# Layer 0: a step without matmuls behind each convolution part, the layer norm a step later, four row differences on VectorE, one convolution step moved

## What was changed

In the convolution each of the three parts gets a seventh step, in which TensorE has no matmul and ScalarE and VectorE read the part's banks out. In `*_ahead` a step is put between the group norm and the layer norm. The row differences of `va` for rows 17 to 33 (`lower`) leave GpSimd's `pool_join` and are made by VectorE in `dve_join`. Of the two convolution steps ahead of the last project step one moves behind it, and the weave with the scan takes the convolution at 16 steps per scan in place of 12.

```diff
--- before.py
+++ after.py
@@ -672,18 +672,21 @@
         yield
         yield
         yield from self.gn.dve(dve, b, xn, [(f"x_in{b % 2}", b, 2), ("prep0", "all")])
+        yield
         yield from self.dve_layer(dve, b)
 
     def pe_ahead(self, pe, b):
         yield
         yield
         yield from self.gn.pe(pe, b)
+        yield
         yield from self.pe_layer(pe, b)
 
     def act_ahead(self, act, b):
         yield
         yield
         yield from self.gn.act(act, b)
+        yield
         yield from self.act_layer(act, b)
 
     def pe_layer(self, pe, b):
@@ -865,7 +868,8 @@
         ig, fg, g2 = self.gb
         ps = B("gates", b)
         act.wait_ge(*S("store", "decay", b - 1))
-        act.wait_ge(*S("parts", b - 1, "lower"))
+        act.wait_ge(*S("parts", b - 1, "last"))
+        act.wait_ge(*S("lower", b - 1))
         act.wait_ge(*S("gate_pe", b, "in"))
         for h in range(2):
             act.activation(ig[:, H(h)], ps[64 * h:64 * h + 12, :], ACT.Copy).then_inc(*S.mark("gate_act", b, "in", 2 * h))
@@ -971,6 +975,7 @@
         pool.wait_ge(*S("qt_pe", b - 1, 1, 2))
         pool.wait_ge(*S("ln_dve", b, 1, "n", 1))
         pool.wait_ge(*S("laid_pe", b - 1, 1, 2))
+        pool.wait_ge(*S("parts", b - 1, "last"))
         pool.memset(self.gs, 0.0).then_inc(*S.mark("zero", "gates", b))
         yield from skip(8)
         for n in range(2):
@@ -1316,6 +1321,13 @@
             dve.wait_ge(*S("join_pe", b, "down", n))
             dve.wait_ge(*S("zero", "pad", b))
             dve.tensor_tensor(inner, r16(B("down", b, n)[:, :]), r16(sl[:, n, :]), AL.add).then_inc(*S.mark("join_dve", b, "y", n))
+            if n == 2:
+                va = self.va[b % 2]
+                for q, (i, j, op) in enumerate(((0, 2, AL.subtract), (1, 2, AL.add), (2, 1, AL.subtract), (3, 1, AL.subtract))):
+                    if q == 0:
+                        dve.wait_ge(*S("join_dve", b, "y", 2))
+                    t = dve.tensor_tensor(va[:, q, 17:34, :], self.ya[:, 17:34, i:i + 31:2], self.ya[:, 17:34, j:j + 31:2], op)
+                t.then_inc(*S.mark("lower", b))
             run(some(self.filter, 4 if n == 2 else 2))
 
     def act_join(self, act, b):
@@ -1339,7 +1351,7 @@
         pool.wait_ge(*S("laid_pe", b, 1, 2))
         pool.memset(ya, 0.0)
         pool.memset(yb, 0.0).then_inc(*S.mark("zero", "pad", b))
-        for key, r0, r1 in (("upper", 0, 17), ("last", 0, 34), ("lower", 17, 34)):
+        for key, r0, r1 in (("upper", 0, 17), ("last", 0, 34)):
             if key == "last":
                 pool.wait_ge(*S("conv_pe", b - 1, 2))
                 pool.wait_ge(*S("halo", b, 1))
@@ -1350,9 +1362,7 @@
                     r, y = slice(64 * h, 64 * h + 64), yb[64 * h:64 * h + 64, 16 - 16 * h:50 - 16 * h, :]
                     t = pool.tensor_tensor(vb[r, n % 2], y[:, :, i:i + 31:2], y[:, :, j:j + 31:2], op)
             else:
-                pool.wait_ge(*S("join_dve", b, "y", 0 if key == "upper" else 2))
-                if key == "lower":
-                    pool.wait_ge(*S("parts", b, "last"))
+                pool.wait_ge(*S("join_dve", b, "y", 0))
                 for q, (i, j, op) in enumerate(parts):
                     t = pool.tensor_tensor(va[:, q, r0:r1, :], ya[:, r0:r1, i:i + 31:2], ya[:, r0:r1, j:j + 31:2], op)
             t.then_inc(*S.mark("parts", b, key))
@@ -1371,7 +1381,8 @@
         both = [slice(0, 64), slice(64, 128)]
         flat = lambda v: v.rearrange("p r n -> p (r n)")
         pe.wait_ge(*S("prep0", "u", 1, 3))
-        pe.wait_ge(*S("parts", b, "lower"))
+        pe.wait_ge(*S("parts", b, "last"))
+        pe.wait_ge(*S("lower", b))
         for n in range(3):
             banks = []
             for q, by in enumerate(("first", "y")):
@@ -1417,13 +1430,14 @@
             dve.tensor_tensor(y[:, 1, :], y[:, 1, :], two[:, 256:512], AL.subtract).then_inc(*S.mark("conv_dve", b, n, "y"))
             dve.wait_ge(*S("conv_dve", b, n, "y"))
             dve.bn_stats(self.stats[:, n, b, :], self.yo[:, n, :]).then_inc(*S.mark("conv_dve", b, n))
+            yield
 
     def sp_conv(self, sp, b):
         S, dst = self.S, self.dram["y"][b]
-        yield from skip(12)
+        yield from skip(13)
         sp.wait_ge(*S("conv_dve", b, 1, "y"))
         sp.dma_start(dst[0:128, :].rearrange("c (h n) -> c h n", h=2), self.yo[:, 0:2, :]).then_inc(*S.landed(f"y_top{b % 2}", b))
-        yield from skip(6)
+        yield from skip(7)
         sp.wait_ge(*S("conv_dve", b, 2, "y"))
         for h in range(2):
             sp.dma_start(dst[128:192, H(h)], self.yo[64 * h:64 * h + 64, 2, :]).then_inc(*S.landed(f"y_out{b % 2}", b, h))
@@ -1448,9 +1462,10 @@
             run(some(g, 4))
             p = project(b)
             run(some(p, 8))
-            run(some(g, 2))
+            run(some(g, 1))
             run(p)
-            weave((scan(b), 24), (g, 12))
+            run(some(g, 1))
+            weave((scan(b), 24), (g, 16))
             if b + 1 < NB:
                 weave((norm(b, 1), 8), (enter(b + 1, 0), 3))
             else:
@@ -1475,8 +1490,8 @@
 
     def pool(self, e, NB):
         self.pool_setup(e)
-        self.stages(NB, lambda b: skip(12), lambda b, part: skip(3), lambda b: self.pool_project(e, b), lambda b: self.pool_chunks(e, b),
-                    lambda b, part: skip(8), lambda b: self.pool_join(e, b), lambda b: skip(18))
+        self.stages(NB, lambda b: skip(13), lambda b, part: skip(3), lambda b: self.pool_project(e, b), lambda b: self.pool_chunks(e, b),
+                    lambda b, part: skip(8), lambda b: self.pool_join(e, b), lambda b: skip(21))
 
     def sp(self, e, NB):
         self.sp_setup(e)
```

## The program it belongs to

```python
seq = x.reshape(bsz, c, hh * ww).transpose(0, 2, 1)
# _vil_block
h = _layernorm(seq, ln_w, ln_b)
x_in, z = jnp.split(h @ w_up + b_up, 2, axis=-1)
x_conv = sum((x_pad[:, t:t + s, :] * conv_k[:, t] for t in range(DCONV))) + conv_b
x_act = jax.nn.silu(x_conv)
q, k, v = x_act @ w_q, x_act @ w_k, x_in
i_pre, f_pre = gin @ w_i + b_i, gin @ w_f + b_f        # gin = [q, k, v]
hs = _mlstm_scan(qh, kh, vh, i_pre, f_pre)             # 12 heads of 32, 1024 steps
h_out = (hn + skip * x_act) * jax.nn.silu(z)           # hn: hs normed by head
x1 = seq + (h_out @ w_down + b_down)
x2 = jax.nn.silu(seq @ w_lin + b_lin)
y = conv2d_3x3(x1 + x2, conv2_w) + conv2_b             # 192 to 192 channels
y = leaky_relu(batchnorm(y))
```

## Baseline

| what | value |
|---|---|
| median of 3 runs | 8747.54 us (8743.06 to 8752.52) |
| the profiled execution | 8753.26 us |
| its span | 8751.5 us |
| TensorE busy (PE) | 7433.0 us, 85% of the span |
| VectorE busy (DVE) | 5686.3 us, 65% |
| ScalarE busy (ACT) | 3834.1 us, 44% |
| GpSimd busy (POOL) | 2230.9 us, 25% |
| convolution matmuls of layer 0 (L1389) | first at 280.8 us, last at 3382.7 us |

### Profiler output for the unedited kernel

The page is one execution under the profiler, slowest core; times in us unless marked ns, Lnnn a source line. Parts: engine busy times, 40 slices in busy tenths (PEclk is TensorE's granted clock), DMA queues, the critical chain, the costliest instruction groups (busy, mean ns, idle before and its releaser), DMA issues.

```text
span 8751.5 us, 96151 instructions
## 1 busy us (share of the span) xinstructions
PE 7433.0 (85%) x35246; PEld 3527.2 (40%) x35246; DVE 5686.3 (65%) x9661; ACT 3834.1 (44%) x7430; POOL 2230.9 (25%) x1862
## 2 busy tenths in 40 slices
PE   7998989999898985668888888888888888888867
PEld 4544444444445553123333433433333333343343
DVE  4666665666666664458667667766866766766774
ACT  4444444444445442444543543543444354354320
POOL 1222222222222221003412421431341242143152
PEclk9899999999999996779999898999989899989988
DMA  1111111111111112015444543554544445455375
GB/s 63 37 38 37 37 37 37 37 42 37 37 40 44 40 40 83 0 52 149 154 130 118 164 143 98 172 150 112 161 157 125 123 154 144 107 166 152 107 220 140
DMA packets 244214, 849.78 MB, mean 97 GB/s; under 512 B 46413, under 2 KB 49177, under 8 KB 243361
## 3 DMA queue, kind: packets, MB, share of 16 engines
q1 hardware_dynamic: 150272, 388.71, 16.6%
q0 software_dynamic: 92160, 453.06, 16.4%
q10 hardware_dynamic: 1312, 1.87, 0.1%
HBM read 602.10 MB, written 89.68 MB: 79 GB/s over the span
## 4 chain that ended last, share of the span: by engine, by line
PE 36%; DVE 15%; DMA 4%; ACT 4%; issue 3%; POOL 1%; SPq 1%; DVEq 0%; ACTq 0%; POOLq 0%
PE ps L2203 7%; PE ps L2648 5%; PE ps L2433 4%; DVE arena L1904 4%; PE ps L2192 3%; PE ps L2659 2%; PE ps L2629 2%; DMA arena<-img,arena 2%; PE ps L2131 2%; PE ps L2319 2%; PE ps L2117 2%; SPq L2682 1%; DVE arena L403 1%; DMA arena<-arena 1%; POOL arena L2466 1%
## 5 line engine op out<-in xcount | busy, mean ns | idle before, releaser
L2466 POOL DMA_INDIRECT arena<-img,arena x1152 | 1379.5, 1197 | 2566.5 <-DMA img<-arena 1812.5
L2363 DVE SCALAR_TENSOR_TENSOR arena<-arena 128x384 f32<-128x384 f32 x1152 | 752.3, 653 | 634.8 <-DMA arena<-img,arena 630.0
L1904 DVE TENSOR_REDUCE arena<-ps 128x2 f32<-128x1024 f32 x768 | 894.5, 1216 | 324.6 <-PE ps L2172 321.8
L2059 ACT ACTIVATE arena<-ps 128x512 f32<-128x512 f32 x1536 | 821.8, 600 | 280.8 <-PE ps L2192 274.6
L985 POOL TENSOR_TENSOR arena<-arena 128x512 f32<-128x512 f32 x384 | 443.0, 1160 | 1951.0 <-DMA arena<-decay 1951.0
L2648 PE MATMUL ps<-arena 128*64 128x512 f32 x3072 | 818.5, 659 | 127.1 <-DMA arena<-arena 72.8
L2203 PE MATMUL ps<-arena 128*64 128x512 f32 x3072 | 869.6, 649 | 0.0
L2433 PE MATMUL ps<-arena 128*96 128x128 f32 x4608 | 636.9, 298 | 93.4 <-DVE arena L2352 93.2
L2433 PEld LDWEIGHTS ps<-arena 128*96 128x96 f32 x4608 | 584.0, 180 | 289.7 <-issue 289.2
L1118 DVE TENSOR_TENSOR arena<-ps,arena 128x512 f32<-128x512 f32 x384 | 265.4, 691 | 504.6 <-issue 270.0
L952 PE MATMUL ps<-arena 128*128 128x512 f32 x1152 | 507.2, 596 | 0.0
(11 more groups left out here) (344 smaller groups left out, 12091.3 us busy)
## 6 DMA issues: line engine op xcount, KB each, us to landing
arena<-arena SPq DMA_DIRECT2D x1024, 144.5 KB, 2.9
arena<-decay SPq DMA_DIRECT2D x384, 256.0 KB, 3.3
img<-arena SPq DMA_DIRECT2D x162, 384.0 KB, 2.6
arena<-img,arena POOLq DMA_INDIRECT x1152, 4.7
arena<-y SPq DMA_DIRECT2D x16, 768.0 KB, 6.4
arena<-x SPq DMA_DIRECT2D x16, 768.0 KB, 6.3
out<-arena SPq DMA_DIRECT2D x16, 768.0 KB
arena<-x SPq DMA_DIRECT2D x16, 512.0 KB, 5.2
```

The source lines that it names most:

```text
L1904: dve.tensor_reduce(out, self.wides[B.at("max", b, g, n, h) // 2].rearrange("p (a b) -> p a b", a=2), AX.X, AL.max).then_inc(*S.mark("max_ ...
L2059: act.activation(self.p[n % 6], B("score", b, n)[:, :], ACT.Exp).then_inc(*S.mark("p_act", b, n))
L2363: dve.scalar_tensor_tensor(gb[:, 0:384], gb[:, 384:768], pp[:, 1, n:n + 1], gb[:, 0:384], AL.mult, AL.add).then_inc(*S.mark("corner_x", b, n))
L2466: pool.indirect_dma_start(self.g[n % 6], None, img, bass.IndirectOffsetOnAxis(ap=ii[:, n:n + 1], axis=0)).then_inc(*S.landed(f"{self.tag}g ...
```

## Forecast, written ahead of the run

TensorE was taken to bound layer 0. Three quarters of its five waits (180.6 us), 135 us, plus 26 us of clock gave 161 us gained, so 8587 us was predicted, with 8510 to 8690 as the range.

## Measured

Change in run time: -0.28%.

| what | before | after |
|---|---|---|
| median of 20 runs | 8749.76 us (8729.75 to 8778.67) | 8727.49 us (8708.75 to 8747.21) |
| ratio after to before | | 0.9972, 95% interval 0.9964 to 0.9979 |
| the profiled execution's span | 8751.5 us | 8718.7 us |

The change gains 22 us where 161 were forecast. First the page of the kernel after.

What follows compares the result with a forecast made beforehand.

Steps and rivals of the forecast that it cites:

- the wait for GpSimd (42.5 us): Layer 0, TensorE: 42.5 us waiting for GpSimd's row differences, to shrink since GpSimd is done about four operations earlier.
- 1.8 us of VectorE's time per image: Four row differences moved to VectorE: about 1.8 us per image, 29 us in all, none of it on the path.
- the waits for the convolution's banks: Layer 0, TensorE: 45.7 and 18.2 us waiting for bank read-outs, attacked by passing one step after each convolution part.
- three quarters of the four other waits: Three quarters of all five TensorE waits, 180.6 us in layer 0, were taken as gained: 135 us.
- the 26 us of clock: Slower matmuls right after waits: 0.86 us per group, two groups in each of 15 images, 26 us more gained.
- the layer norm comes a step behind the group norm: Layer 0: this move goes at TensorE's 39.4 us wait for the group norm ahead of the mean matmuls.
- general discount of a quarter: Only three quarters of 180.6 us counted: VectorE and ScalarE are closer behind TensorE, so part of each wait returns elsewhere.
- The join's wait, 34.8 us: TensorE's wait for gated values at the join, to shrink because the second half's norm can start earlier on VectorE.
- The rival named in the prediction: VectorE becomes the limit, no wait shrinks and 29 us are added: 8777 us; slower by over 0.2% had chance 0.06.
- another operation's 423 ns: VectorE's time for a 128x256 operation, from which the four 272-element differences were put at about 1.8 us per image.

## Looking back

### Why the prediction was wrong

The main cause: the layer norm, moved one scan step later, costs 219 us. With it put back and all else of the change kept, the kernel took 8508.5 us, against 8727.5 with the whole change and 8752.0 before (median of the runs beside it). The rest of the change is worth 243 us, and nine tenths of it are given back.

- **What was seen rightly.** TensorE bounds layer 0, and its waits are what can be had. The four row differences on VectorE, alone, took the kernel from 8752.0 to 8679.1 us; the wait for GpSimd (42.5 us) fell to 4.9. The prediction gave these operations 1.8 us of VectorE's time per image (29 us in all) and put none of it on the path. The size was wrong: they take 4.4 us per image, 1166 ns each, and one at its shortest 430 ns. That they cost next to nothing on the path agrees with the run: the waiting and half-clock time that they end had been put at 64 us from the traces, and 73 came. The convolution's empty steps and the moved step gained 171 us on top of that, between two kernels that differ in nothing else. In the changed kernel the waits for the convolution's banks, 45.7 and 18.2 us, are gone. Here the sum was too small: three quarters of the four other waits (141.2 us) and the 26 us of clock are 132 us, and these parts measured 243.
- **The step that failed.** The prediction took "the layer norm comes a step behind the group norm" as one of the gains, with the 39.4 us that TensorE waited ahead of the mean matmuls. These did go. But the step was judged by the wait that it removes and not by what it comes to stand in front of. Alone, on the kernel before, it made 8880.6 us out of 8752.0, a loss of 129 us; among the other parts of the change it costs 219. In place of a gain of some 30 us (three quarters of 39.4) stand two new waits of TensorE ahead of its transposes, 116.1 us in all, and the slower clock behind them. The prediction had only a general discount of a quarter for waits that come back elsewhere.
- **The mechanism.** Each half of the layer norm's second part is a chain inside one step: variance matmuls, reciprocal root on ScalarE (1.3 us), scaling on VectorE. A step later, the last of them comes behind scan step 16. On VectorE it is then followed in the same step by the first reduce of another norm (1.75 us), and by step 17, in which VectorE empties the bank of the state update. TensorE's transposes need VectorE there: they waited 4.6 us per image on average, 64.2 us in all. With the layer norm a step earlier the chain comes behind step 15, VectorE has step 16 in between, and in the image looked at TensorE waited 1.32 us at this place. With only variance and scaling moved later, the kernel took 8704.7 us, so 196 of the 219 us hang on that half. With the other norm's start moved out of the way, the changed kernel took 8669.1 us, so the meeting of the two norms is only a part of it. The other new wait, 3.7 us per image, stands at the state update three scan steps earlier. It was there with only variance and scaling moved too, with 3.1 us. The timelines suggest why: VectorE is as late there with the layer norm a step earlier, but TensorE then has 2.1 us of variance matmuls to do meanwhile. No run tested that alone. Giving the transposes another bank there gave 8714.2 us and a wait of 5.7 us for another read of VectorE, so the lateness of VectorE counts and not the bank.
- **The clock, mis-sized.** The prediction gave 26 us to half-clock time, as a bonus for waits removed. In the changed kernel the granted clock from 600 to 3000 us is 0.91, with the layer norm put back it is 0.97, and of the 13.7 us per image between the two (204.8 and 191.2) 9.3 are slower matmuls and only 4.4 are waiting. It came as a loss: the new waits are of 3.7 and 4.6 us, longer than those that they replace (3.3 us for each of the longest kind), and the matmuls behind them soon ran at 1.2 GHz: from 1239.49 to 1243.00 us, right behind one of them, the granted clock is 0.50, and two matmuls that take 1.12 us at 2.4 GHz took 1.92. That it is the length of the waits that does it is not shown. The Trainium skill, page "TensorE: Matmul & The Clock Gate", Part 1, says that a gate passes half of the clock pulses unless the engine has been busy lately; the trace agrees, since slower matmuls follow each of these waits in all 14 images that have them.
- **The join's wait, 34.8 us, did not shrink.** The prediction counted on it too, since the read-out of the last convolution part leaves VectorE's way and the norm that feeds the join can start earlier. The chain that feeds the join passes through ScalarE, where a square stands behind up-projection activations that wait for TensorE itself. From the changed kernel's timeline:

```profile
1277.25 1.27 ACT L798 ACTIVATE arena<-ps,arena 128x512 f32<-128x512 f32 x2 [1.71 <-PE ps L730]
1278.41 1.48 ACT L1236 ACTIVATE arena<-arena 128x1536 f32<-128x1536 f32 x1
...
1279.92 1.75 DVE L1210 TENSOR_REDUCE arena<-arena 128x48 f32<-128x1536 f32 x1 [3.94 <-ACT arena L1236]
...
1281.83 0.74 DVE L1269 SCALAR_TENSOR_TENSOR arena<-ps,arena 128x512 f32<-128x512 f32 x1
...
1282.68 3.57 PE L1286 MATMUL ps<-arena 128*128 128x512 f32 x4 [2.48 <-DVE arena L1269]
```

VectorE waits 3.94 us for the square (L1236), so an earlier start only waits longer there. As far as the timeline shows, the wait is tied to TensorE's own up-projection and moves along with it; no run changed that order. In the kernel with the layer norm put back and in the one with the differences alone it is 34.8 us as well.

- **The rival named in the prediction,** that VectorE becomes the limit and 8777 us come out, did not occur: VectorE is busy 66% of the span after, 65% before, and with all its added work but the old place of the layer norm the kernel took 8508.5 us. Not the amount of its work but its order ahead of a read-out counted.

### What to carry to other kernels

In a program woven by hand, moving a step has two sides: the wait that it ends, and the work that it now stands in front of on every engine that it passes through. Before moving a chain that goes TensorE, ScalarE, VectorE within one step, list what VectorE owes TensorE in the next step, and keep the chain away from it. Time each part of a combined change alone: here the convolution's steps and the row differences gained 243 us, the layer norm's step lost 219, and the sum looked like a change that does little. The Trainium skill, page "Perfetto Trace Analysis", Matmuls, advises to rotate through PSUM banks so that the emptying of one overlaps the next group; here another bank for the waiting transposes gave 8714.2 us against 8727.5, a difference that the intervals do not separate from none, because VectorE was late with both banks.

### What the runs showed of the hardware that was not expected

The same wait does not always cost the same. In the kernel before, the matmuls of one scan step waited 1.34 us in two successive images; after the one they ran at full clock, after the other at half (timeline of TensorE, kernel before):

```profile
1246.63 1.13 PE L1071 MATMUL ps<-arena 128*128 128x512 f32 x2 [1.34 <-DVE arena L1091]
...
1247.82 0.97 PE L1040 MATMUL ps<-arena 128*128 128x33 f32 x8
...
1451.94 1.93 PE L1071 MATMUL ps<-arena 128*128 128x512 f32 x2 [1.34 <-DVE arena L1091]
...
1454.10 1.76 PE L1040 MATMUL ps<-arena 128*128 128x33 f32 x8
```

The granted clock was 1.00 from 1246.60 to 1251.00 us and 0.53 from 1451.90 to 1456.00, and in the 6 us ahead of either wait TensorE had been busy without a break at a granted clock of 1.00. The stretch from the mean matmuls to the join took 64.3 us in the first image and 66.8 us in the second. So images of the kernel before take about 205 or about 208 us. In the changed kernel the fall came behind the longer waits every time, and each image takes 204.7 to 204.9 us. That is no more than the shorter ones before; but with the layer norm put back images take 187.5 to 194.6 us.

VectorE's elementwise work seems to take longer while GpSimd forms row differences. From 600 to 3000 us the multiply-adds of the four-tap filter on VectorE (128x1024) take 1625 ns on average in the kernel before and 1385 ns in the changed one, where GpSimd has four operations fewer per image. The moved operations took 430 ns at the shortest but 1329 ns in the median, and in the image looked at GpSimd was at its remaining differences meanwhile. So the estimate from another operation's 423 ns gave less than half of what they took. No run took GpSimd's work away altogether: that it is the cause is likely, but not shown.
